# Top-k attention of a decoder: both selection masks made on GpSimd as bytes, score copies interleaved, small copies moved to GpSimd

### What is the reference?

```python
q = _split_heads(jnp.einsum('bsd,ed->bse', query, Wq))      # 2 x 16 heads x 512 x 16
k = _split_heads(jnp.einsum('bsd,ed->bse', key, Wk))        # 2 x 16 heads x 1024 x 16
v = _split_heads(value)
scores = jnp.einsum('bhqa,bhka->bhqk', q, k) * SCALE
soft = jax.nn.softmax(scores, axis=-1)
vals, idx = jax.lax.top_k(soft, 64)
hard = jnp.zeros_like(soft).at[b_i, h_i, q_i, idx].set(vals)
w = hard / (hard.sum(axis=-1, keepdims=True) + 1e-09)
e = jnp.einsum('bhqv,bhva->bhqa', w, v)
```

### What does the change do?

- The mask above the pivot moves from ScalarE (Relu) to GpSimd: an add of the negated pivot and a multiply by 2^100, written as saturating bytes (0 or 255) to the upper byte of a bf16 buffer whose lower bytes were zeroed once. The mask below the threshold, already on GpSimd, is made the same way from a subtract and a multiply by -2^100, in place of a subtract and a min. Both now go through TensorE with 0.5 times the identity.
- Scores of the next head are made and copied tile by tile: three of the four tiles within the loop over k, the last behind it. The copies now wait for `b_total` too, as they overwrite the tiles that it reads.
- The copies of the values (`b_vh`) and of the log (`b_log`) move from VectorE to GpSimd. GpSimd zeroes both mask buffers once at the start. The final test gets two small operations that look for values near zero.

```diff
 U32 = mybir.dt.uint32
+U8 = mybir.dt.uint8
 ALU = mybir.AluOpType
...
 MASKED = -1.0e30
-HUGE = 2.0 ** 126
+STEEP = 2.0 ** 100
+FLAT = 2.0 ** -60
...
         ones_bf = sb("ones_bf", [P, P], BF16)
-        raised = sb("raised", [P, P], BF16)
-        lowered = sb("lowered", [P, P], BF16)
+        halved = sb("halved", [P, P], BF16)
         blockmask = sb("blockmask", [P, P])
...
                    .rearrange("p (a n) -> p a n", a=2))
+        above_top = b_above.bitcast(U8).rearrange("p a (n c) -> p a n c", c=2)[:, :, :, 1]
+        unsel_top = b_unsel.bitcast(U8).rearrange("p a (n c) -> p a n c", c=2)[:, :, :, 1]
         b_dead = (sq[:, 0, :].bitcast(BF16),
...
                 for hh in range(2):
-                    last = nc.tensor.matmul(wide[1][:, 512 * hh:512 * hh + 512], lowered[:],
+                    last = nc.tensor.matmul(wide[1][:, 512 * hh:512 * hh + 512], halved[:],
                                             b_above[:, k % 2, 512 * hh:512 * hh + 512], start=False, stop=True)
...
                 if kt == 0:
-                    pe.wait_ge(sem("b_unsel"), i * 16 + (4 * j + 4))
+                    pe.wait_ge(sem("b_unsel"), i * 20 + (5 * j + 4))
                     pe.wait_ge(sem("b_shiftT"), i * 4 + (j + 1))
...
                     last = nc.tensor.matmul(ps[:, k * P:(k + 1) * P], b_unsel[:, j % 2 * 4 + k, kt * P:(kt + 1) * P],
-                                            raised[:], start=False, stop=(k == TB - 1))
+                                            halved[:], start=False, stop=(k == TB - 1))
                 last.then_inc(sem("b_turned"), 1)
...
                             b_turn(*two, kt)
+                    if more and k >= 1:
+                        b_scores(*nxt, k - 1)
                 if one:
                     b_shifts(*one)
-                for k in range(TB):
-                    if more:
-                        b_scores(*nxt, k)
-                    if two:
-                        for kt in (2 * k, 2 * k + 1):
-                            b_attend(*two, kt)
+                if more:
+                    b_scores(*nxt, 3)
+                if two:
+                    for kt in range(CTB):
+                        b_attend(*two, kt)
...
                 act.wait_ge(sem("b_scores"), i * 16 + (4 * j + k + 1))
-                wait(act, "b_unsel", i * 16 + (4 * (j - 2) + k + 1))
+                wait(act, "b_unsel", i * 20 + (5 * (j - 2) + k + 1))
+                wait(act, "b_total", i * 16 + (4 * (j - 2) + k + 1))
                 nc.scalar.activation(b_x[:, j % 2 * 4 + k, :], wide[0][:], ACT.Copy).then_inc(sem("b_s_copied"), 1)
-            def b_excess(i, j, k):
+            def b_sign(i, j, k):
...
                     act.wait_ge(sem("b_pivot"), i * 4 + (j + 1))
-                wait(act, "b_below", i * 16 + (4 * j + k - 1))
-                nc.scalar.activation(b_above[:, k % 2, :], b_x[:, j % 2 * 4 + k, :], ACT.Relu,
-                                     bias=b_npiv[:, j % 2, k:k + 1]).then_inc(sem("b_above"), 1)
-
-            def b_sign(i, j, k):
-
                 wait(act, "b_signs", i * 16 + (4 * j + k))
...
                     if one:
-                        if k == 0:
-                            b_excess(*one, 0)
-                        if k < 3:
-                            b_excess(*one, k + 1)
                         b_sign(*one, k)
-                        if k >= 1:
-                            b_total(*one, k - 1)
+                    if two:
+                        b_weights(*two, 2 * k)
+                    if one and k >= 1:
+                        b_total(*one, k - 1)
+                    if two:
+                        b_weights(*two, 2 * k + 1)
+                    if more and k >= 1:
+                        b_copy(*nxt, k - 1)
                     if three and k == 1:
                         b_out_row(*three)
-                    if two:
-                        for kt in (2 * k, 2 * k + 1):
-                            b_weights(*two, kt)
                 if one:
+                    b_total(*one, 3)
                     b_shift_row(*one)
-                    b_total(*one, 3)
                 if more:
-                    for k in range(TB):
-                        b_copy(*nxt, k)
+                    b_copy(*nxt, 3)
...
-            def b_unsel_of(i, j, k):
-
+            def b_above_of(head, k):
+
+                j = head % 4
                 if k == 0:
-                    wait(pool, "b_turned", i * 32 + 8 * (j - 1))
-                pool.wait_ge(sem("b_least"), i * 16 + (4 * j + k + 1))
-                nc.gpsimd.tensor_scalar(b_unsel[:, j % 2 * 4 + k, :], b_x[:, j % 2 * 4 + k, :], b_ext[:, j % 2, k, 10:11],
-                                        0.0, ALU.subtract, ALU.min).then_inc(sem("b_unsel"), 1)
-
-            def b_slot(i, j):
-
-                for k in range(TB):
-                    b_unsel_of(i, j, k)
+                    pool.wait_ge(sem("b_pivot"), head + 1)
+                wait(pool, "b_below", 4 * head + k - 1)
+                nc.gpsimd.tensor_scalar(above_top[:, k % 2, :], b_x[:, j % 2 * 4 + k, :], b_npiv[:, j % 2, k:k + 1],
+                                        STEEP, ALU.add, ALU.mult).then_inc(sem("b_above"), 1)
+
+            def b_unsel_of(head, k):
+
+                j = head % 4
+                if k == 0:
+                    wait(pool, "b_turned", 8 * (head - 1))
+                pool.wait_ge(sem("b_least"), 4 * head + k + 1)
+                nc.gpsimd.tensor_scalar(unsel_top[:, j % 2 * 4 + k, :], b_x[:, j % 2 * 4 + k, :], b_ext[:, j % 2, k, 10:11],
+                                        -STEEP, ALU.subtract, ALU.mult).then_inc(sem("b_unsel"), 1)
+
+            def b_values(head):
+
+                wait(pool, "b_oT_ps", head - 1)
+                nc.gpsimd.tensor_copy(b_vh[:, head % 2, :], vB[:, head * (CTB * V1):(head + 1) * (CTB * V1)]
+                                      ).then_inc(sem("b_vh"), 1)
+
+            def b_logged(head):
+
+                pool.wait_ge(sem("b_least"), 4 * head + 4)
+                nc.gpsimd.tensor_copy(b_log[:, head * LOG:(head + 1) * LOG],
+                                      b_ext[:, head % 2].rearrange("p k n -> p (k n)")).then_inc(sem("b_unsel"), 1)
...
                 pool.wait_ge(sem(f"stored{n}"), 16 * len(B_UNITS) // 4)
+            nc.gpsimd.memset(b_above, 0.0).then_inc(sem("pool_step"), 1)
+            nc.gpsimd.memset(b_unsel, 0.0).then_inc(sem("pool_step"), 1)
+            pool.wait_ge(sem("pool_step"), 8)
             for head in range(HEADS):
-                b_slot(head // 4, head % 4)
-
+                b_values(head)
+                b_above_of(head, 0)
+                b_above_of(head, 1)
+                for k in range(TB):
+                    b_unsel_of(head, k)
+                    if k < 2:
+                        b_above_of(head, k + 2)
+                b_logged(head)
...
             nc.vector.tensor_copy(ident_bf[:], ident[:])
-            nc.vector.tensor_scalar(raised[:], ident[:], HUGE, None, ALU.mult)
-            nc.vector.tensor_scalar(lowered[:], ident[:], -HUGE, None, ALU.mult)
+            nc.vector.tensor_scalar(halved[:], ident[:], 0.5, None, ALU.mult)
             nc.vector.tensor_copy(ones_bf[:], ones[:])
...
                 one = one if picked else None
-                if one:
-                    wait(dve, "b_oT_ps", i * 4 + (j - 2))
-                    nc.vector.tensor_copy(b_vh[:, one[1] % 2, :], vB[:, bass.ds((one[0] * 4 + one[1]) * (CTB * V1), CTB * V1)]
-                                          ).then_inc(sem("b_vh"), 1)
                 if now:
...
                     b_least(*one, 3)
-                    dve.wait_ge(sem("b_least"), one[0] * 16 + (4 * one[1] + 4))
-                    h = one[1] % 2
+                if now:
                     if more:
                         dve.wait_ge(sem("b_s_copied"), nxt[0] * 16 + (4 * nxt[1] + 1))
-                    stepped(nc.vector.tensor_copy(b_log[:, bass.ds((one[0] * 4 + one[1]) * LOG, LOG)],
-                                                  b_ext[:, h].rearrange("p k n -> p (k n)")))
-                if now:
-                    if not one:
-                        dve.wait_ge(sem("b_s_copied"), nxt[0] * 16 + (4 * nxt[1] + 1))
+                    wait(dve, "b_unsel", i * 20 + 5 * (j - 1))
+                    gate(1)
                     after(there)
...
             dve.wait_ge(sem("b_out"), HEADS)
-            dve.wait_ge(sem("b_unsel"), HEADS * TB)
+            dve.wait_ge(sem("b_unsel"), HEADS * (TB + 1))
...
                                                 op0=ALU.is_gt, op1=ALU.max))
-            nc.vector.tensor_reduce(b_worst[:, 1:2], same[:, :, 3], AX.X, ALU.max)
+            link(nc.vector.tensor_tensor(same[:, :, 4:6], log[:, :, 0:11:10], log[:, :, 0:11:10], ALU.mult))
+            link(nc.vector.tensor_scalar(same[:, :, 4:6], same[:, :, 4:6], FLAT ** 2, None, ALU.is_lt))
```

(1 more changed line is left out.)

### What did one profiled run look like?

One profiled execution on the slowest core, in us unless ns is written; L12 is line 12 of the kernel. 1 busy time (PEld: TensorE's weight loads), 2 busy tenths in 40 slices (PEclk: granted clock), 3 DMA queues, 4 the chain that ended last, 5 costly groups with the idle time before them and its releaser, 6 DMA issues.

```text
span 1727.9 us, 22107 instructions
## 1 busy us (share of the span) xinstructions
PE 1329.4 (77%) x5229; PEld 549.9 (32%) x5296; DVE 1118.8 (65%) x5400; ACT 984.9 (57%) x1668; POOL 499.2 (29%) x149
## 2 busy tenths in 40 slices
PE   6695388788877787787788778878855679999987
PEld 2451122222222222222222222222212345555664
DVE  5636877776686776767676777677538745554635
ACT  5324576566666766676577567757611247775331
POOL 0400354344434543453345335434500000000000
PEclk9896588876797888878778878887777889999968
DMA  7014000000000000000000000000010021110001
GB/s 280 0 52 144 3 10 18 11 10 10 13 16 10 9 18 10 10 10 18 10 9 12 16 9 9 17 12 1 1 20 1 11 94 44 43 44 15 1 0 50
DMA packets 34511, 46.25 MB, mean 27 GB/s; under 512 B 5186, under 2 KB 27252, under 8 KB 33652
## 3 DMA queue, kind: packets, MB, share of 16 engines
q1 hardware_dynamic: 34420, 45.32, 7.9%
HBM read 36.39 MB, written 8.91 MB: 26 GB/s over the span
## 4 chain that ended last, share of the span: by engine, by line
PE 40%; DVE 30%; ACT 17%; issue 9%; DMA 1%; SPq 1%; POOL 0%; DVEq 0%; ACTq 0%; POOLq 0%; another core or an unknown queue 0%
DVE work L1432 5%; DVE work L1490 5%; PE wide L492 4%; DVE work L1489 4%; PE bank L797 4%; ACT w_qkvT L1030 4%; PE wide L611 4%; PE wide L609 4%; ACT sq L1036 4%; PE wide L587 3%; PE wide L485 3%; PE wide L608 3%; ACT w_qkvT L1045 3%; PE wide L568 3%; PE wide L787 2%
## 5 line engine op out<-in xcount | busy, mean ns | idle before, releaser
L1260 POOL TENSOR_SCALAR work<-work 128x1024 bf16<-128x1024 f32 x128 | 473.3, 3702 | 710.5 <-DVE work L1450 417.5
L1432 DVE MAX8 work<-work 128x8 f32<-128x64 f32 x2048 | 320.8, 220 | 8.6 <-ACT work L1023 8.6
L587 PE MATMUL wide<-w_qkvT,lowered 128*128 128x512 bf16 x256 | 117.2, 555 | 170.2 <-ACT w_qkvT L1030 170.2
L1030 ACT ACTIVATE w_qkvT<-work 128x1024 bf16<-128x1024 f32 x128 | 142.8, 1139 | 173.5 <-DVE work L1505 173.5
L568 PE MATMUL wide<-work,w_conv2T 128*128 128x512 bf16 x481 | 183.0, 465 | 74.6 <-DVE work L1450 37.7
L1023 ACT ACTIVATE work<-wide 128x1024 f32<-128x1024 f32 x128 | 130.3, 1018 | 124.1 <-PE wide L568 121.7
L1447 DVE MAX8 work<-wide 128x8 f32<-128x1024 f32 x128 | 156.8, 1225 | 0.4
L1445 DVE TENSOR_SCALAR work<-below,work 128x9 f32<-128x9 f32 x128 | 58.4, 456 | 147.0 <-ACT sq L1036 123.1
L1036 ACT ACTIVATE sq<-work 128x1024 bf16<-128x1024 f32 x128 | 145.4, 1136 | 0.0
L1045 ACT ACTIVATE w_qkvT<-work 128x1024 bf16<-128x1024 f32 x128 | 145.2, 1135 | 0.0
L609 PE MATMUL wide<-sq,ones_bf 3*128 3x512 bf16 x256 | 128.0, 500 | 7.3 <-issue 4.9
(11 more groups left out here) (290 smaller groups left out, 1997.5 us busy)
## 6 DMA issues: line engine op xcount, KB each, us to landing
work<-bk_dram SPq DMA_DIRECT2D x64, 96.0 KB
bk_dram<-work SPq DMA_DIRECT2D x8, 384.0 KB, 5.7
w_conv2T<-bq_dram SPq DMA_DIRECT2D x64, 48.0 KB
work<-dq_dram SPq DMA_DIRECT2D x64, 48.0 KB
work<-dk_dram SPq DMA_DIRECT2D x64, 48.0 KB
vB<-in_ctxV SPq DMA_DIRECT2D x1, 2176.0 KB, 8.5
ctxT<-in_ctxT SPq DMA_DIRECT2D x1, 2048.0 KB, 17.6
work<-bk_dram SPq DMA_DIRECT2D x32, 64.0 KB
```

The lines of the kernel that those rows point to most:

```text
L587: last = nc.tensor.matmul(wide[1][:, 512 * hh:512 * hh + 512], lowered[:], b_above[:, k % 2, 512 * hh:512 * hh + 512], start=False, stop=True)
L1030: nc.scalar.activation(b_above[:, k % 2, :], b_x[:, j % 2 * 4 + k, :], ACT.Relu, bias=b_npiv[:, j % 2, k:k + 1]).then_inc(sem("b_above"), 1)
L1260: nc.gpsimd.tensor_scalar(b_unsel[:, j % 2 * 4 + k, :], b_x[:, j % 2 * 4 + k, :], b_ext[:, j % 2, k, 10:11], 0.0, ALU.subtract, ALU.min).t ...
L1432: return nc.vector.max(b_cand[:, j % 2, :, blk * TB + k], runs[:, :, blk, :])
```

### How fast was the old version?

| what | value |
|---|---|
| time, three runs | 1723.84, 1732.31, 1733.89 us |
| profiled execution: time, span | 1730.13 us, 1727.9 us |
| mean granted TensorE clock, share of full | 0.821 |
| busy of the span: PE, DVE, ACT, POOL | 77%, 65%, 57%, 29% |
| PE, DVE, ACT, POOL busy from 600 to 700 us | 78.18, 71.54, 64.79, 41.87 us |
| ScalarE, mean of one: Relu L1030, Sign L1036, total Exp L1045 | 1139, 1136, 1135 ns |
| ScalarE, mean of one: copy of scores L1023, weights Exp L1053 | 1018, 587 to 590 ns |
| chain that ended last, 640 to 716 us: largest shares | issue 11.1%, MAX8 L1432 10.1%, sort L1490 7.5% and L1489 7.3%, PE L611 5.8%, PE L609 5.7% |

### What happened to the run time?

Slower: a run takes 0.94% more time than it did.

The changed kernel takes 1745.05 us (median of six, 1741.42 to 1751.32) against 1729.27 us for the kernel before: ratio 1.0094, interval 1.0068 to 1.012, so 0.9% or 16 us slower; the prediction gave 0.06 to a time within 1%. Its profiled execution has a span of 1744.2 us. ScalarE lost 139 us of work (984.9 to 845.9 us), as intended, and the time did not follow.

What follows compares the result with a forecast made beforehand. Bound by 32 near-equal slots of about 34.2 us: new slot 11.7 + 4.1 + three tiles at 4.8 = 30.2, plus 0.4 waits, 30.6 us; 3.6 less times 31 is about 112, giving 1,620 us, range 1,565 to 1,690.

Steps and rivals of the forecast that it cites:

- three tiles at 4.8: In each new slot, after the first `b_least`, three tiles follow at 4.8 us each.
- the sum of ScalarE's work per tile: ScalarE's cadence per tile, 4.72 us before, hardly moves: Relus go out, score copies come in, about 4.6 us.
- the whole gain that was forecast: Each slot gets 3.6 us shorter, times 31 slots about 112 us, with the gain at the ends.
- about 4.7 us a tile: TensorE gets two more matmuls per tile and may hold 4.7 us too.
- Sort and both ends together: Sort 11.7 us; next sort spared VectorE's 3.07 us idle; first `b_least` about 1 us earlier.
- 11.7 + 4.1: In the new slot, sort 11.7 us, then mask, matmuls and first `b_least` 4.1 us.
- the 30.6: New slot length in us: 30.2 plus 0.4 for out-of-step waits, 3.6 less than before.
- GpSimd's price: GpSimd's mask, an add and a multiply on 128x1024, takes 1.05 us in place of 3.70.
- The case that it named for a slower kernel: Eight byte masks at 3.70 us, 29.6 per slot, delay tiles and copies: about 1,760 us; slower by over 1%: 0.09.

### Why was the prediction wrong?

- **The main cause.** In the list of ScalarE the change moves the copy of the output row from before the weight Exps to behind them and behind the new score copy. TensorE needs that row for eight small transposes that stand in its list ahead of the third tile's matmuls, and VectorE waits for the third tile. The mean distance from the second tile to the third goes from 5.07 to 8.23 us a head. With that one call put ahead of the weight Exps again (and of the total Exp, one place earlier than before the change) and nothing else touched, the kernel takes 1641.74 us in place of 1745.05: ratios to the kernel before of 0.9472 and 1.0094, some 6% apart, about 103 us. Two parts are seen in the traces. TensorE idles for the row ahead of the transposes, 2.14 us in the mean of 32 heads, where it was 0.41; sorted by granted clock, slots with the row late are 1.6 us longer than slots of the same clock with the row early (9.31 against 7.67 us at half clock). And the clock is lower: behind that idle time the transposes took 1.88 us or more in 27 of 32 heads, against 9 of 32 with the row early, where the rest took 1.06. The Trainium skill says, in PSUM — Partial Sum Buffer, section Engine vs sequencer instructions, that ScalarE's queue is strict FIFO and that matmuls start in program order. The trace agrees: the row's copy starts at 667.25 us, behind the start of the score copy at 666.35, and the third tile's matmuls at 669.70, behind the transposes at 667.88.

- **The step that failed** was the term "three tiles at 4.8", 14.4 us a slot, put down from the sum of ScalarE's work per tile (about 4.6 us) with TensorE near 4.7. The three distances measured 3.80, 8.23 and 5.97, together 18.0 us. The 3.6 us between are the whole gain that was forecast. ScalarE's work was summed rightly, and it even got idle time. What sets the second distance is a loop through two in-order lists: ScalarE's row behind its score copy, behind TensorE's score matmuls; TensorE's third tile behind the row. The diff showed that a call which feeds TensorE had changed its place, and the prediction put nothing down for it.

- **A second, smaller miss in the same term.** The prediction let TensorE hold about 4.7 us a tile with two more matmuls in it. In slots at half clock throughout, the third-to-fourth distance was 4.83 us before the change (7 slots) and 5.84 us in the changed kernel with the row early (3 slots); the two score matmuls take 1.03 to 1.06 us at that clock. At full clock it was 3.15 and 4.52 us, so there the tile does stay under 4.8.

- **What was right.** The sort now starts right behind the last tile: 5.19 us became 1.67. The first tile comes 1.1 us earlier after the pivot, since the Sign no longer stands behind two Relus. Sort and both ends together were forecast at 11.7 + 4.1 and measured 11.71 + 3.02 + 1.67, 16.4 us. With the row's copy moved back the three distances together are 14.4 us, as forecast, the time of 1642 us lies 22 above the forecast of 1,620, and the slot of 31.4 us is 0.8 over the 30.6. That the 14.4 comes out is in part luck: it is a mean of slots at full and at half clock, with 4.67 and 7.67 us from the second tile to the third, and the prediction says nothing of the clock.

- **GpSimd's price was wrong and did not matter.** The prediction took 1.05 us for both masks; the one with a subtract takes 3.71. The case that it named for a slower kernel, eight slow masks a slot that hold back the tiles and copies at about 1,760 us, came true for four of the masks and close to it in time, but not by that road: with the subtract made an add, which brings the mask to 1.12 us (and compares with the wrong sign, at the same sizes and order), the time is 1745.27 us. With GpSimd's order changed, so that the third mask above the pivot stands ahead of every slow one and the fourth behind one in place of two, it is 1746.01 us. Only once the row is out of the way does TensorE wait for the fourth mask, 0.7 us in the mean of 30 slots.

- **Which part of the change costs.** The interleaving alone, on the kernel before, takes 1799.0 us against 1726.56, 4.1% more, with 8.43 us from the second tile to the third. The masks and small copies on GpSimd are worth some 3% beside it (1799.0 to about 1745). They alone, without the interleaving, were not tried, nor was the interleaving alone with the row early; so how the 5% that the kernel with the row early gains over the kernel before divides between the two is open.

- **What stays open.** The third-to-fourth distance (3.96 us before, 5.97 after) was put down to the Sign behind the score copy. About 1 us of it is the two score matmuls that now stand in TensorE's list, as above. It fell to 4.97 with the row's copy moved alone; moving the score copies behind the Signs as well brought it to 4.75 and left the time at 1641.15 us, with the slow mask as a wait in 17 of 30 slots. How the rest divides between the Sign, the third tile's lateness and the clock was not settled. Nor was why the clock is still at half in 9 of 29 slots with the row early, or why the sort grew by 0.3 us.

### What carries over to other kernels?

When calls are reordered in a software pipeline, list for each one that moved who waits for it, and where that waiter stands in its own engine's order. Summed work per engine and tile gives a lower bound only; a copy of 0.57 us, three places later in one list, cost about 100 us here, part of it through a lower TensorE clock. A slow instruction on an engine with slack is not the suspect just because it is slow: change its duration alone and see whether the time follows.

### What was unexpected of the hardware?

- GpSimd's tensor_scalar on 128x1024 f32 takes 1.12 us with add and multiply (bytes out, at a stride of two), but 3.70 to 3.71 with subtract and min, add and min (both bf16 out) or subtract and multiply (strided bytes out).
- TensorE's eight 17-column transposes take 1.06 us or 1.88 to 1.89 us in most heads, and a pair of 512-column matmuls behind them 0.60 or 1.03 to 1.04 us (half clock). In the changed kernel, with 2.14 us of idle time ahead in the mean, 27 of 32 heads had the long transposes; with the row early and no idle time, 9 of 32 still had them. So the low clock comes more often behind the gap, but not only there. Over 300 to 1,100 us the mean granted clock is 0.79 with the gap and 0.84 without.
